# Second scan stage of a vision-tower kernel: where the decay, the input product, the output product and the residual sums are computed

## The diff under test

The decay `a` is written by ScalarE into PSUM (banks 0 to 3) instead of SBUF. The input product `dtx` x B is computed whole (128 x 864) on GpSimd, from a copy of the spread B in SBUF; `dtx` is made on GpSimd too. The output product is computed whole on VectorE, reading the spread C from PSUM, and one state late: after scan q comes the product of state q-1; `y` has four buffers. The skip term becomes matmuls with a diagonal matrix into the same sum in PSUM; the gate reads that sum. The projection adds `dst` with an identity matmul, ScalarE moves it to `dst`, and GpSimd adds each group to the residual within the stage; `add_block` is gone.

```diff
@@ -1871,20 +1871,26 @@
     finish(nc, sems)
...
+def mamba_scan_block(nc, m, w, load, xc, gate, dt, coef, rates, dst, total):
+    C, W, YS = DI // 128, DI // 128 * N, 4
+    s = carve(m.scratch[:], {f"{k}{j}": (128, (C, N), F32) for j in range(2) for k in ("b", "h")}
+              | {f"y{j}": (128, (W,), F32) for j in range(YS)}
+              | {f"bc{j}": (128, (1, N), F32) for j in range(2)}
+              | {"pick": (96, (32,), BF16), "skip": (128, (C, 128), F32), "dtx": (128, (C, N), F32),
                  "gated": (128, (C, N), F32)})
-    names = ("act_turn", "pick", "zero", "spread", "a", "b", "scan", "c", "y", "pool_y", "sum", "dtx", "skip", "gated", "out", "added")
+    names = ("act_turn", "pool_turn", "pick", "zero", "skip", "spread_b", "spread_c", "copied", "a", "b", "scan", "y",
+             "sum", "dtx", "gated", "out", "moved", "total")
     sems = signals(nc, "mscan", *names)
     S = dict(zip(names, sems))
     bl = lambda t: t.rearrange("p (b l) -> p b l", l=L)
     flat = lambda t: t.rearrange("p c t -> p (c t)")
+    banks = lambda k: flat(m.psum[:, k:k + 2, :])
+    a = [banks(2 * j)[:, 0:W] for j in range(2)]
+    acc = banks(4)[:, 0:W]
+    by_chunk = lambda t: t.rearrange("p (c t) -> p c t", c=C)
     with nc.Block() as block:
         @block.sync
         def _(sp):
@@ -1894,153 +1900,190 @@
         def _(pe):
             pe.wait_ge(m.loaded, m.due)
             pe.wait_ge(S["pick"], 1)
+            pe.wait_ge(S["skip"], C)
+            def spread_b(g, n):
+                pe.wait_ge(S["copied"], STATES * g + n + 1)
+                nc.tensor.matmul(m.psum[:, 6, 0:N], s["pick"][:, n:n + 1].broadcast_to([96, 128]),
+                                 coef[:, span(g, N)], start=True, stop=True).then_inc(S["spread_b"], 1)
+            def spread_c(g, n):
+                pe.wait_ge(S["y"], STATES * g + n + 2)
+                nc.tensor.matmul(m.psum[:, 7, 0:N], s["pick"][:, STATES + n:STATES + n + 1].broadcast_to([96, 128]),
+                                 coef[:, span(g, N)], start=True, stop=True).then_inc(S["spread_c"], 1)
+            def skip(g, first):
+                if not first:
+                    pe.wait_ge(S["moved"], 2 * g)
+                for c in range(C):
+                    for at, end in ((0, 512), (512, W)):
+                        lo, hi = max(at, c * N), min(end, c * N + N)
+                        if lo < hi:
+                            nc.tensor.matmul(acc[:, lo:hi], s["skip"][:, c, :],
+                                             xc[:, c, bass.ds(g * N + (lo - c * N), hi - lo)],
+                                             start=lo == at, stop=False)
+            def add(g, q):
+                pe.wait_ge(S["y"], STATES * g + q + 3)
+                for lo, hi in ((0, 512), (512, W)):
+                    last = nc.tensor.matmul(acc[:, lo:hi], m.identity[:], s[f"y{q % YS}"][:, lo:hi],
+                                            start=False, stop=q == STATES - 1)
+                last.then_inc(S["sum"], 1)
             def out(g, c):
                 if c == 0:
                     pe.wait_ge(S["gated"], g + 1)
-                pe.wait_ge(S["added"], 2 * g + c + 2)
                 for k in range(C):
...
+                    nc.tensor.matmul(m.psum[0:P, 4 + c, 0:N], w["Wout"][:, k, c * P:c * P + P],
+                                     s["gated"][:, k, :], start=k == 0, stop=False)
+                nc.tensor.matmul(m.psum[0:P, 4 + c, 0:N], m.identity[0:P, 0:P], dst[:, c, span(g, N)],
+                                 start=False, stop=True).then_inc(S["out"], 1)
+            def group(i, first, final):
+                for q in range(STATES):
+                    if q == 1 and not first:
+                        out(i - 1, 0)
+                    spread_c(i, q)
+                    if q + 3 < STATES:
+                        spread_b(i, q + 3)
+                    elif not final:
+                        spread_b(i + 1, q + 3 - STATES)
                     if q == 0 and not first:
...
+                        add(i - 1, STATES - 1)
+                    if q == 1 and not first:
                         out(i - 1, 1)
-
-            group(0, True)
-            with pe.Fori(1, GROUPS) as i:
-                group(i, False)
+                    if q == 2:
+                        skip(i, first)
+                        add(i, 0)
+                    if q == 3:
+                        add(i, 1)
+                    if q == 4:
+                        add(i, 2)
+                    if q >= 4:
+                        add(i, q - 1)
+            for n in range(3):
+                spread_b(0, n)
+            group(0, True, False)
+            with pe.Fori(1, GROUPS - 1) as i:
+                group(i, False, False)
+            group(GROUPS - 1, False, True)
+            add(GROUPS - 1, STATES - 1)
             for c in range(2):
                 out(GROUPS - 1, c)
         @block.scalar
         def _(act):
-            act.sem_inc(S["a"], 2)
+            act.sem_inc(S["copied"], 1)
             act.wait_ge(S["zero"], 2)
-            with act.Fori(0, GROUPS) as i:
+            def move(g, c):
+                act.wait_ge(S["out"], 2 * g + c + 1)
+                own_wait(act, S["act_turn"])
+                nc.scalar.activation(dst[:, c, span(g, N)], m.psum[0:P, 4 + c, 0:N], ACT.Copy).then_inc(S["moved"], 1)
+            def group(i, first):
                 for q in range(STATES):
-                    act.wait_ge(S["scan"], STATES * i + q + 1)
+                    at = STATES * i + q
+                    act.wait_ge(S["spread_b"], at + 1)
+                    act.wait_ge(S["b"], at + 1)
+                    nc.scalar.activation(s[f"bc{q % 2}"][:, 0, :], m.psum[:, 6, 0:N], ACT.Copy).then_inc(S["copied"], 1)
+                    if q in (4, 5) and not first:
+                        move(i - 1, q - 4)
+                    act.wait_ge(S["scan"], at + 1)
                     own_wait(act, S["act_turn"])
                     for c in range(C):
-                        last = nc.scalar.activation(bl(s[f"a{q % 2}"][:, c, :])[:, :, 1:L],
+                        last = nc.scalar.activation(bl(a[q % 2][:, c * N:c * N + N])[:, :, 1:L],
                                                     bl(dt[:, c, span(i, N)])[:, :, 1:L],
                                                     ACT.Exp, scale=rates[:, c, q:q + 1])
                     last.then_inc(S["a"], 1)
-                    act.wait_ge(S["spread"], STATES * i + q + 1)
-                    act.wait_ge(S["pool_y"], STATES * i + q + 1)
-                    nc.scalar.activation(s[f"c{q % 2}"][:, 0, :], m.psum[:, 2 * (q % 2) + 1, 0:N],
-                                         ACT.Copy).then_inc(S["c"], 1)
+            group(0, True)
+            with act.Fori(1, GROUPS) as i:
+                group(i, False)
+            for c in range(2):
+                move(GROUPS - 1, c)
         @block.gpsimd
         def _(pool):
-            pool.sem_inc(S["pool_y"], 2)
-            with pool.Fori(0, GROUPS) as i:
+            pool.sem_inc(S["b"], 2)
+            def add(g):
+                pool.wait_ge(S["moved"], 2 * g + 2)
+                own_wait(pool, S["pool_turn"])
+                h = total[:, :, span(g, N)]
+                nc.gpsimd.tensor_tensor(h, dst[:, :, span(g, N)], h, ALU.add).then_inc(S["total"], 1)
+            def group(i, first):
+                pool.wait_ge(S["b"], STATES * i + 2)
+                own_wait(pool, S["pool_turn"])
+                nc.gpsimd.tensor_tensor(s["dtx"], dt[:, :, span(i, N)], xc[:, :, span(i, N)],
+                                        ALU.mult).then_inc(S["dtx"], 1)
+                pool.wait_ge(S["dtx"], i + 1)
                 for q in range(STATES):
...
+                    at = STATES * i + q
+                    pool.wait_ge(S["copied"], at + 2)
+                    pool.wait_ge(S["scan"], at + 1)
+                    nc.gpsimd.tensor_tensor(s[f"b{q % 2}"], s["dtx"], s[f"bc{q % 2}"].broadcast_to([128, C, N]),
+                                            ALU.mult).then_inc(S["b"], 1)
+                    if q == 8 and not first:
+                        add(i - 1)
+            group(0, True)
+            with pool.Fori(1, GROUPS) as i:
+                group(i, False)
+            add(GROUPS - 1)
         @block.vector
         def _(dve):
-            for k, v in (("y", 2), ("scan", 2), ("sum", 2), ("added", 2), ("out", 2)):
+            for k, v in (("y", 2), ("scan", 2)):
                 dve.sem_inc(S[k], v)
             dve.wait_ge(m.loaded, m.due)
             nc.vector.tensor_copy(s["pick"], w["pick"]).then_inc(S["pick"], 1)
+            for c in range(C):
+                nc.vector.tensor_scalar(s["skip"][:, c, :], m.identity[:], w["D"][:, c:c + 1], None, ALU.mult
+                                        ).then_inc(S["skip"], 1)
             for j in range(2):
...
+                nc.vector.memset(a[j].rearrange("p (b l) -> p b l", l=L)[:, :, 0:1], 0.0).then_inc(S["zero"], 1)
```

(64 more changed lines are left out.)

## The computation

```python
dt = jax.nn.softplus(log_dt @ w_dt + b_dt)
A = -jnp.exp(A_log)
A_bar = jnp.exp(dt[..., None] * A)                        # decay
Bu = dt[..., None] * B_coef[:, :, None, :] * xc[..., None]  # input product
def step(hst, inp):
    Ab, bu, c = inp
    hst = Ab * hst + bu                                   # scan over the tokens
    return (hst, jnp.einsum('bds,bs->bd', hst, c))        # output product, sum over states
...
y = y + xc * D_skip
y = y * jax.nn.silu(z)
x = residual + y @ w_out
```

## Baseline

| what | value |
|---|---|
| time, median of 3 | 3601.68 us (3596.44 to 3607.28) |
| the profiled execution's own time | 3586.24 us |
| its span | 3584.5 us |
| VectorE (DVE) busy, share of the span | 1679.7 us, 47% |
| GpSimd (POOL) busy, share of the span | 651.4 us, 18% |
| first scan of the changed stage starts | 1789.4 us |
| last scan of the changed stage starts | 2270.8 us |
| DVE groups in the stage: scan L2024, input product L2015, output product L2033 | 128 x 2049 ns, 128 x 1026 ns, 128 x 442 ns |
| once per group: skip L1991, gate L1995, add of the projection L2001 | 24 x 503 ns, 8 x 1057 ns, 16 x 454 ns |

### Its profile

The page is one execution under the profiler, slowest core; times in us unless marked ns, Lnnn a source line. Parts: engine busy times, 40 slices in busy tenths (PEclk is TensorE's granted clock), DMA queues, the critical chain, the costliest instruction groups (busy, mean ns, idle before and its releaser), DMA issues. The chain is left out here.

```text
span 3584.5 us, 42818 instructions
## 1 busy us (share of the span) xinstructions
PE 2559.9 (71%) x11238; PEld 1722.9 (48%) x11238; DVE 1679.7 (47%) x3174; ACT 993.6 (28%) x2108; POOL 651.4 (18%) x731
## 2 busy tenths in 40 slices
PE   7873888898899798698665555518999321678864
PEld 4642666653455476355333333317777221357632
DVE  2456444313899623206599999621111386111143
ACT  1242111134333322324644444312222010112201
POOL 0001000100000010000033333241111457112273
PEclk9776666697899899898799999759999655889986
DMA  4133000111000020000000000005454100024386
GB/s 171 40 124 109 0 0 0 48 44 69 0 0 0 27 80 6 17 0 8 3 1 0 0 0 0 6 29 168 155 168 138 48 21 11 0 89 155 116 65 62
DMA packets 78104, 177.50 MB, mean 50 GB/s; under 512 B 31603, under 2 KB 48706, under 8 KB 74114
## 3 DMA queue, kind: packets, MB, share of 16 engines
q1 hardware_dynamic: 57728, 147.86, 12.2%
q0 software_dynamic: 14720, 21.63, 4.9%
q10 hardware_dynamic: 5600, 7.38, 0.6%
HBM read 125.05 MB, written 51.77 MB: 49 GB/s over the span
## 5 line engine op out<-in xcount | busy, mean ns | idle before, releaser
L2663 DVE TENSOR_TENSOR scratch<-scratch,psum 128x384 f32<-128x384 f32 (+1 forms) x128 | 71.0, 554 | 521.4 <-ACT scratch L2637 521.4
L1972 POOL TENSOR_TENSOR scratch<-scratch 128x576 f32<-128x576 f32 x128 | 180.2, 1408 | 661.1 <-DVE scratch L2024 646.0
L2024 DVE TENSOR_TENSOR_SCAN scratch<-scratch 128x864 f32<-128x864 f32 x128 | 262.2, 2049 | 0.7
L1183 PE MATMUL psum<-scratch,weights 128*96 128x288 f32 x768 | 240.1, 438 | 20.2 <-DVE scratch L1249 20.2
L2588 PE MATMUL psum<-scratch,full 128*128 128x192 f32 (+1 forms) x1024 | 210.4, 351 | 46.2 <-ACT scratch L2628 27.6
L1925 PE MATMUL psum<-scratch,identity 128*128 128x288 f32 x768 | 216.5, 419 | 24.3 <-POOL scratch L1972 24.3
L1955 ACT ACTIVATE scratch<-full,rates 128x280 f32 x384 | 174.8, 518 | 124.3 <-DVE scratch L2024 121.6
L2588 PEld LDWEIGHTS psum<-scratch,full 128*128 128x128 f32 (+1 forms) x1024 | 170.9, 195 | 76.5 <-issue 76.5
L452 PE MATMUL psum<-full,weights 96*116 x384 | 136.5, 519 | 82.7 <-DVEq L480 41.7
L2555 POOL DMA_INDIRECT scratch<-rows,scratch x100 | 91.1, 911 | 554.9 <-DMA scratch<-tokens 517.0
L1925 PEld LDWEIGHTS psum<-scratch,identity 128*128 128x128 f32 x768 | 142.5, 197 | 64.3 <-issue 16.2
(11 more groups left out here) (399 smaller groups left out, 4744.4 us busy)
## 6 DMA issues: line engine op xcount, KB each, us to landing
y<-zeros SPq DMA_DIRECT2D x30, 1152.0 KB, 6.9
full<-a_w SPq DMA_DIRECT2D x28, 1152.0 KB, 4.9
full<-a_w SPq DMA_DIRECT2D x28, 576.0 KB
full<-f_Wgu SPq DMA_DIRECT2D x22, 696.0 KB, 4.2
full<-f_W SPq DMA_DIRECT2D x16, 576.0 KB, 4.1
full<-f_Wdown SPq DMA_DIRECT2D x22, 348.0 KB
y<-scratch ACTq DMA_DIRECT2D x50, 144.0 KB, 3.9
scratch<-patches SPq DMA_DIRECT2D x8, 864.0 KB, 4.4
```

The lines of the kernel that those rows point to most:

```text
L1183: last = nc.tensor.matmul(m.psum[0:P, 6 + c, 0:N], w["Wout"][:, q, c * P:c * P + P], s[f"y{q % 2}"], start=q == 0, stop=q == CH - 1)
L1972: nc.gpsimd.tensor_tensor(s[f"y{q % 2}"][:, OWN:C, :], s[f"h{q % 2}"][:, OWN:C, :], s[f"c{q % 2}"].broadcast_to([128, C - OWN, N]), ALU.mu ...
L2024: nc.vector.tensor_tensor_scan(flat(s[f"h{q % 2}"]), flat(s[f"a{q % 2}"]), flat(s[f"b{q % 2}"]), 0.0, ALU.mult, ALU.add).then_inc(S["scan" ...
```

## A guess before measuring

VectorE was taken to bound the scan stage: 487 us becomes about 400 us, plus 7 us for the dropped add stage, less 2 us for the start, 92 us, taken as 90. Forecast 3512 us, range 3494 to 3550 us.

## Measured

New time over old: 0.9713, so faster.

The changed kernel takes 3499.11 us (median of 4, 3497.75 to 3502.27), the kernel before 3603.8 us (median of 4). The ratio is 0.9713, 95% interval 0.9696 to 0.9731: faster by 104.7 us.

A forecast was written before the change was run, and what follows sets the result against it.

The forecast's parts named there:

- VectorE is the bound, and work taken from it counts in full: Scan stage: VectorE is busy 456.32 of 487 us; keeping only the scan and one product brings it to about 400 us.
- The other engines: Scan loop: all stay below 3.05 us per state: GpSimd 2.1 us, ScalarE 1.75 us, TensorE 2.2 us.
- The waits: Each state: the scan waits for the product just ahead of it; 3.0 to 3.1 us per state, 128 x 3.05 = 390 us.
- The boundaries between groups: Between groups: work and waits of 8 us each shrink to the gate with a small wait, 1.3 us, 10 us in all.
- The former add stage and the ends: Residual add stage, 7.4 us on VectorE, goes, less 2 us for the longer start.
- The term of the start: Start of the scan stage: it gets longer, costing 2 us.
- GpSimd would not slow VectorE: Scan loop: every VectorE operation has a PSUM operand after the change, so no slowing beside GpSimd is expected.
- the strongest way to the other side: Scan slowed by GpSimd all the same: 1.1 us more per state, stage 541 us, kernel near 3650 us; chance of slower 0.05.

## Review

### Why the prediction was right

The main cause: VectorE's own sequence of operations is the path through this stage, before and after, and the change takes 94.2 us of operations and waits from it: 38 us in the 128 steps ("states") of the loop, 52 us at the seven boundaries between groups of 16 states, 4 us at the two ends. The stage, with the former add stage, went from 505.96 to 411.76 us in the traces, while the rest of the kernel runs the same instructions. Beside each other on one chip once more, the two kernels took 3583.43 and 3491.07 us, 92.4 us apart (ratio 0.9724, interval 0.9693 to 0.9755).

- **VectorE is the bound, and work taken from it counts in full.** Right. The pace was 3.30 us per state and is 3.00: 0.36 us less for the third of the output product that went, 0.11 less for the scan, 0.18 more for the wait of the scan on the product ahead of it. With a product of 128 x 288 put back on VectorE in every state, the size of the third that left it, the stage took 45.0 us more and the state 3.37 us. The other engines had the room that was forecast: GpSimd's product is 2.05 us of 3.00 (forecast 2.1), ScalarE is busy 1.8 us per state (1.75), TensorE 2.2 us (2.2).
- **The waits.** I forecast 3.05 us for a state, with the scan's wait for the product ahead of it. That hand-over costs 0.10 us after the product (1.13 us from product start to scan start for a product of 1.03), more than the forecast left for it. The sum came out too high all the same, by 6 us, because it kept the 1.99 us from scan to product of the kernel before, and that is now 1.88 us: the scan takes 1.96 us instead of 2.07. In the kernel before it read two SBUF tiles and waited 0.11 us for the end of GpSimd's product; the forecast saw the danger of such waits after the change and not that the scan already had one. So about 12 of the 38 us come from the decay's move to PSUM and not from less work, and the forecast gave that move no gain.
- **The boundaries between groups.** The larger part of the gain, 52 us of the 94, against 38 us from the pace; the forecast's own terms were 55 and 32 us, so two small errors of opposite sign met in its sum. Before, each boundary cost VectorE 8.9 us beyond the pace: 1.75 for `dtx` and a wait of 1.21 behind it, 1.34 for the skip term, 1.06 for the gate, a wait of 2.14 for the projection and two adds. After, it is 1.4 us, close to the 1.3 forecast. With the skip term alone back on VectorE the stage took 13.8 us more (some 2 of them from a gate slowed beside GpSimd, which the kernel before didn't have), with the adding of the projection alone 10.4 us more. The rest is read from the rows of before and wasn't tried by itself: `dtx` and its waits, 0.16 + 1.75 + 1.21 = 3.1 us at seven boundaries, some 22 us, and the wait of 2.14 us for the projection, which in that last test was only 0.93 us, some 8 us more. Of the 1.75 us of `dtx`, 0.72 are waiting too: with GpSimd idle it took 1.03 us.
- **The former add stage and the ends.** The end is 7.8 us shorter (7 forecast), the start 3.6 us longer (2 forecast). The term of the start was too small by one conversion on VectorE, which took 2.01 us beside GpSimd's first operation instead of 0.18 us.
- **GpSimd would not slow VectorE.** This was the danger named, and the step on which the whole gain rests. It held in the loop, and only because of where the decay lies: with the decay back in SBUF and nothing else changed, so that the scan reads two SBUF tiles, it took 2.96 us instead of 1.96, the state 4.02 us, the stage 144.6 us more, and the kernel 3637.73 us against 3588.68 us of the kernel before beside it, 1.3% slower than it. The scan waits until GpSimd's product has all but ended (1.15 us of it were left, the wait was 1.0); it isn't run at half speed, which by my estimate would have given 2.6 us. With GpSimd idle a scan of two SBUF tiles takes 1.96 us. The Trainium skill, "SBUF — State Buffer", section "Who interferes with whom", says that a VectorE instruction with two SBUF inputs contends with a GpSimd instruction that reads SBUF, and one with at most one SBUF input, outside the modes with two ports, doesn't; the traces agree on both, 2.96 us and 1.96 us. The slower ending I had named as the strongest way to the other side put a state at 4.15 us; it is what happens without the decay in PSUM. That its price came so close is partly luck: it was worked out as a loss in proportion to the overlap, 0.75 us for 1.4, and not as a wait for the end.
- **The output product one state late.** I gave it no gain, and it has none: with the output product right behind its own scan, instead of behind the next one, the state took 2.95 us and the stage 409.94 us, 1.8 us less. One wait between two VectorE operations is exposed either way.
- **The number.** 3512 us forecast, 3499.11 measured. In the stage the sum was 92 us and the trace has 94.2. The difference of the medians on record, 104.7 us, is 10 us more than the stage explains. The two kernels beside each other once more were 92.4 us apart (88 to 110 by the interval), and code that the change doesn't touch moved by 11 us between executions, so those 10 us are most likely not the change's; they are most of what brought the time near the lower end of the range, 3494 us, and no run settles where they come from.

### What to carry to other kernels

When work is to move from VectorE to GpSimd, first give every VectorE operation that will run beside it one operand in PSUM: here that was the difference between 94 us gained and a kernel 1.3% slower than before. A duration in a profile can hide such a wait, since it counts into the operation's own time: compare the same operation beside GpSimd and without it (here 2.07 and 1.96 us). Look at the group boundaries apart from the steady loop: the loop here looked like the whole cost, but more than half of the gain (52 of 94 us) came from once-per-group operations and from waits of VectorE for TensorE. To see whether an engine sets the pace, add a small operation to it and compare what the state grows by (here 0.36 us) with the operation's own time (0.43 us, 0.35 from its start to the next one's).

### What the hardware showed that I had not expected

**The wait for GpSimd ends 0.14 to 0.15 us before GpSimd's recorded end.** With 1.15 us of GpSimd's product left the scan waited 1.0 us, and with 0.26 us left, in the kernel before, 0.11 us.

**A small conversion can wait for a whole GpSimd operation.** At the start of the changed stage, VectorE's cast of 96 x 32 from SBUF to SBUF takes 2.01 us; before, it took 0.18 us with GpSimd idle. In the timeline of the changed kernel it ends together with GpSimd's `dtx`, and less its own 0.18 us it starts 0.14 us before that end:

```profile
1786.97 2.00 POOL L2023 TENSOR_TENSOR scratch<-full 128x864 f32<-128x864 f32 x1 [353.72 <-DVEq L2043]
1787.00 2.01 DVE L2045 CAST scratch<-weights 96x32 bf16<-96x32 f32 x1 [0.99 <-PEq L62]
```

This cast has a single SBUF input, so the rule of two inputs alone would not have told it, and it is half of the 3.6 us by which the first scan starts later: the diagonal matrix, the first spread, its copy and GpSimd's first input product all come behind it. The Trainium skill, "SBUF — State Buffer", section "Who interferes with whom", says that copies and casts can enter a mode with two ports, which contends with GpSimd; this row agrees with it, though no run here changed the cast or its neighbour.

**A wait of a VectorE operation for the one just ahead of it has a price.** From product start to scan start it is 1.13 us with the wait (changed kernel) and 0.97 us without it (with the output product right behind its own scan); from scan start to product start 1.98 us with it and 1.88 us without. The Trainium skill, "VectorE: DVE Perf Modes", section "The DRAIN you can't avoid", reports no extra cost of a semaphore between chained copies; in this loop it is 0.10 to 0.16 us each time, and the measurement decides.
